# A recurrent FFN on one core: the normalisation at a batch change on ScalarE, the last update written into the x1 tile, the constant row added by POOL

## The diff under test

ScalarE normalises: the activation Identity with a scale and a bias, the bias being minus mean times scale, which VectorE computes once for all rows. It does so in the slot of the unit's first tanh, once the unit's last transposes and statistics of the old batch are done. VectorE's last update of a batch writes PSUM times a hundredth of the reciprocal deviation, plus the x1 tile, into the x1 tile. POOL adds the row `c_sum` to the x1 tile beforehand, in pieces of 128x256, four in each of steps 1 to 8 of a batch, and scales the last reciprocal deviations. The order of the tanh among ScalarE's operations is as it was.

```diff
--- before.py
+++ after.py
@@ -151,6 +151,8 @@
 
         g_hi = sb("g_hi", [P, GR, UT, CB, P], F32R)
         g_lo = sb("g_lo", [P, GR, UT, CB, P], F32R)
+        x_shift = sb("x_shift", [P, HALVES])
+        rstd_g = sb("rstd_g", [P, UNITS, UT])
         ps = ctx.enter_context(nc.psum_tensor("ps", [P, 8, 512], F32))
 
 
@@ -219,8 +221,10 @@
         f_sub = sem("g_hi_subtracted")
         f_lc = sem("g_lo_copied")
         f_mm = sem("product_done")
-        f_end = sem("last_state")
-        f_out = sem("out_ready")
+        f_sh = sem("x1_shift_ready")
+        f_n = sem("normalised")
+        f_rg = sem("last_rstd_scaled")
+        f_c = sem("constant_added")
         passed = {e: sem(f"passed_{e}") for e in ("sp", "dve")}
 
@@ -282,7 +286,7 @@
                         sp.dma_start(tiles(x1_sb, b % 2, u), unit(x1, b, u)).then_inc(f_ld[b % 2][u], 16)
                 if b >= 1:
                     for u in range(UNITS):
-                        sp.wait_ge(f_out, (b - 1) * UNITS + u + 1)
+                        sp.wait_ge(f_z, (b * STEPS - 1) * UNITS + u + 1)
                         sp.dma_start(unit(out, b - 1, u), tiles(x1_sb, (b - 1) % 2, u)).then_inc(f_st[u], 16)
             for u in range(UNITS):
                 sp.wait_ge(f_st[u], 16 * BATCHES)
@@ -348,26 +352,47 @@
 
             scan_slots(pool, HALVES, HBODY, (-8, 7, 8, 9), slot, peeled=2)
 
-            def slot(k, j, live):
-                if live(4) and (j - 4) % 2 == 1:
-
-                    n, u = k * UNITS + j - 4, (j - 4) % UNITS
-                    pair = slice(u - 1, u + 1)
-                    pool.wait_ge(f_bn, n + 1)
-                    nc.gpsimd.tensor_tensor(ve[:, pair], st[:, pair, :, 2],
-                                            eps_sum[:].rearrange("p (u t) -> p u t", t=UT),
-                                            ALU.add).then_inc(f_ve, 2)
-                    pool.wait_ge(f_ve, n + 1)
-                    nc.gpsimd.tensor_tensor(rstd[:, pair], ve[:, pair],
-                                            exponent[:].rearrange("p (u t) -> p u t", t=UT),
-                                            ALU.pow).then_inc(f_rs, 2)
-                if live(0):
-
-                    u = j % UNITS
+            def power(k, u, last_step):
+
+                n, pair = k * UNITS + u, slice(u - 1, u + 1)
+                pool.wait_ge(f_bn, n + 1)
+                nc.gpsimd.tensor_tensor(ve[:, pair], st[:, pair, :, 2],
+                                        eps_sum[:].rearrange("p (u t) -> p u t", t=UT),
+                                        ALU.add).then_inc(f_ve, 2)
+                pool.wait_ge(f_ve, n + 1)
+                nc.gpsimd.tensor_tensor(rstd[:, pair], ve[:, pair],
+                                        exponent[:].rearrange("p (u t) -> p u t", t=UT),
+                                        ALU.pow).then_inc(f_rs, 2)
+                if last_step:
+
+                    pool.wait_ge(f_rs, n + 1)
+                    nc.gpsimd.tensor_scalar(rstd_g[:, pair], rstd[:, pair], 1.0 / GAIN, None,
+                                            ALU.mult).then_inc(f_rg, 2)
+
+            def step_of_all(k, first=False, last=False, with_c=None):
+                for j in range(UNITS):
+                    if j % 2 == 1 and not (j < 4 and isinstance(k, int) and k == 0):
+                        power(k if j >= 4 else k - 1, (j - 4) % UNITS, last if j >= 4 else first)
                     pool.wait_ge(f_t, k * UNITS + j + 1)
-                    nc.gpsimd.tensor_tensor(state[:, u], state[:, u], th[:, j % TR], ALU.add).then_inc(f_u, 1)
-
-            scan_slots(pool, SLOTS, UNITS, (0, 4), slot)
+                    nc.gpsimd.tensor_tensor(state[:, j], state[:, j], th[:, j % TR], ALU.add).then_inc(f_u, 1)
+                    if with_c is not None and j % 2 == 0:
+
+                        buf, u = with_c
+                        t = x1_sb[:, buf, u, j // 2 * C:(j // 2 + 1) * C]
+                        nc.gpsimd.tensor_tensor(t, t, c_sum[:].unsqueeze(1), ALU.add).then_inc(f_c, 1)
+
+            for b in range(BATCHES):
+                first = b * STEPS
+                step_of_all(first, first=b > 0)
+                pool.wait_ge(f_n, (b + 1) * UNITS)
+                with pool.Fori(0, UNITS) as i:
+                    step_of_all(i + (first + 1), with_c=(b % 2, bass.ds(i, 1)))
+                with pool.Fori(first + 1 + UNITS, first + STEPS - 1) as k:
+                    step_of_all(k)
+                step_of_all(first + STEPS - 1, last=True)
+            for u in (5, 7):
+                power(BATCHES * STEPS - 1, u, True)
+
 
 
         @block.tensor
@@ -470,7 +495,7 @@
                     pe.wait_ge(f_lc, m0 + m + 1)
 
                     if not (isinstance(m0, int) and m0 + m < 2):
-                        pe.wait_ge(f_z, m0 + UNITS + m - 1)
+                        pe.wait_ge(f_z, m0 + m - 1)
                 parts = [(g, w, c) for c in range(CB) for g, w in ((g_hi, w_hi), (g_hi, w_lo), (g_lo, w_hi))]
                 for t in tiles:
                     for n, (g, w, c) in enumerate(parts):
@@ -573,7 +598,23 @@
 
             scan_slots(act, HALVES, HBODY, (-6, -4, -3, 0, 2, 5), slot, peeled=2)
 
-            def slot(k, j, live):
+            def normalise(b, u):
+
+                act.wait_ge(f_ld[b % 2][u], 16 * (b // 2 + 1))
+                if b == 0:
+                    act.wait_ge(f_sh, 1)
+                else:
+                    act.wait_ge(f_tp, (b * STEPS - 1) * UNITS + u + 1)
+                    act.wait_ge(f_bn, (b * STEPS - 1) * UNITS + u + 1)
+                for t in range(UT):
+                    tile = (b * UNITS + u) * UT + t
+                    last = nc.scalar.activation(state[:, u, t * C:(t + 1) * C],
+                                                x1_sb[:, b % 2, u, t * C:(t + 1) * C], ACT.Identity,
+                                                bias=x_shift[:, tile:tile + 1], scale=x_rstd[:, tile:tile + 1])
+                last.then_inc(f_n, 1)
+                act.wait_ge(f_n, b * UNITS + u + 1)
+
+            def slot(k, j, live, batch=None):
                 m0 = k * UNITS
                 if live(3):
 
@@ -599,12 +640,23 @@
                                          ACT.Copy).then_inc(f_lc, 1)
                 if live(0):
                     m = j
-                    act.wait_ge(f_z, m0 + m + 1)
+                    if batch is None:
+                        act.wait_ge(f_z, m0 + m + 1 - UNITS)
+                    else:
+                        normalise(batch, m)
                     freed(act, f_u, m0 + m - TR + 1)
                     nc.scalar.activation(th[:, m % TR], state[:, m % UNITS], ACT.Tanh,
                                          scale=1.0 / GAIN).then_inc(f_t, 1)
 
-            scan_slots(act, SLOTS, UNITS, (0, 2, 3), slot)
+            for b in range(BATCHES):
+                first = b * STEPS
+                for j in range(UNITS):
+                    slot(first, j, lambda l, s=first * UNITS + j: s >= l, batch=b)
+                with act.Fori(first + 1, first + STEPS) as k:
+                    for j in range(UNITS):
+                        slot(k, j, lambda l: True)
+            for j in range(3):
+                slot(BATCHES * STEPS, j, lambda l, j=j: l > j)
 
 
         @block.vector
@@ -767,15 +819,6 @@
             scan_slots(dve, HALVES, HBODY, (-8, -7, -3, 0, 1, 4, 7, 9), slot, peeled=2)
 
 
-            def normalise(b, u):
-
-                dve.wait_ge(f_ld[b % 2][u], 16 * (b // 2 + 1))
-                for t in range(UT):
-                    tile = (b * UNITS + u) * UT + t
-                    last = V.tensor_scalar(state[:, u, t * C:(t + 1) * C], x1_sb[:, b % 2, u, t * C:(t + 1) * C],
-                                           x_mv[:, tile, 0:1], x_rstd[:, tile:tile + 1], ALU.subtract, ALU.mult)
-                last.then_inc(f_z, 1)
-
             def rest(m0, m):
 
                 q, r = (m % 2) * 2, m % GR
@@ -804,12 +847,24 @@
                     last = V.scalar_tensor_tensor(state[:, u, t * C:(t + 1) * C],
                                                   ps[:, q + t // 2, t % 2 * C:(t % 2 + 1) * C],
                                                   rstd[:, u, t:t + 1], c_bc[:], ALU.mult, ALU.add)
-                return last
+                last.then_inc(f_z, 1)
+
+            def result(b, u):
+
+                m, q = ((b + 1) * STEPS - 1) * UNITS + u, 4 + (u % 2) * 2
+                dve.wait_ge(f_mm, m + 1)
+                dve.wait_ge(f_rg, b * UNITS + u + 1)
+                dve.wait_ge(f_c, (b + 1) * UNITS * UT)
+                for t in range(UT):
+                    y = x1_sb[:, b % 2, u, t * C:(t + 1) * C]
+                    last = V.scalar_tensor_tensor(y, ps[:, q + t // 2, t % 2 * C:(t % 2 + 1) * C],
+                                                  rstd_g[:, u, t:t + 1], y, ALU.mult, ALU.add)
+                last.then_inc(f_z, 1)
 
             dve.wait_ge(s_xrg, B)
             dve.wait_ge(s_xmc, B)
```

(22 more changed lines are left out.)

## The program it belongs to

```python
x = x + gnn(layernorm(x), adj, gnn_W, gnn_a)      # graph attention, 4 heads, elu
def step(h):
    h = h + 0.01 * tanh(h)
    h = h * sigmoid(h)
    h = layernorm(h, ln_w, ln_b)
    return h @ W.T + b
y = layernorm(x)
for _ in range(30):
    y = step(y)
out = x + y
```

## Where the time went without the edit

| what | value |
|---|---|
| median of three runs | 4564.87 us (4564.65 to 4568.33) |
| profiled execution, its own time | 4564.51 us |
| its span in the trace | 4562.7 us |
| TensorE (PE) busy | 4381.6 us, 96% |
| VectorE (DVE) busy | 4376.2 us, 96% |
| ScalarE (ACT) busy | 3693.7 us, 81% |
| POOL busy | 3468.6 us, 76% |
| mean granted TensorE clock | 0.976 |

### Its profile

One profiled execution on the slowest core, in us unless ns is written; L12 is line 12 of the kernel. 1 busy time (PEld: TensorE's weight loads), 2 busy tenths in 40 slices (PEclk: granted clock), 3 DMA queues, 4 the chain that ended last, 5 costly groups with the idle time before them and its releaser, 6 DMA issues.

```text
span 4562.7 us, 106915 instructions
## 1 busy us (share of the span) xinstructions
PE 4381.6 (96%) x36300; PEld 4272.5 (94%) x36300; DVE 4376.2 (96%) x9464; ACT 3693.7 (81%) x5634; POOL 3468.6 (76%) x2448
## 2 busy tenths in 40 slices
PE   7999996999999999999999989999999899999998
PEld 6888886999999998999999989999999899999998
DVE  7999997999999999999999999999999999999999
ACT  6888886888888877888888868888888688888886
POOL 2444444888888877888888868888888688888886
PEclk9999997999999999999999999999999899999999
DMA  2222223000000001000000020000000100000001
GB/s 62 70 69 70 70 69 118 1 0 0 0 0 0 0 14 60 0 0 0 0 0 0 0 74 0 0 0 0 0 0 0 37 0 0 0 0 0 0 0 37
DMA packets 87701, 85.50 MB, mean 19 GB/s; under 512 B 4720, under 2 KB 87536, under 8 KB 87664
## 3 DMA queue, kind: packets, MB, share of 16 engines
q1 hardware_dynamic: 87664, 85.08, 5.9%
HBM read 51.51 MB, written 33.55 MB: 19 GB/s over the span
## 4 chain that ended last, share of the span: by engine, by line
PE 83%; DVE 9%; issue 6%; ACT 1%; POOL 0%; DVEq 0%; DMA 0%; SPq 0%; POOLq 0%; ACTq 0%
PE ps L477 57%; PE ps L495 19%; PE ps L508 3%; DVE x_sb L669 3%; PE ps L424 2%; PE ps L459 1%; DVE x_st L730 1%; DVE state L775 1%; DVE g_st L739 1%; DVE x_sb L691 0%; DVE state L804 0%; DVE hn L714 0%; PE ps L412 0%; DVE mxl L689 0%; PE ps L401 0%
## 5 line engine op out<-in xcount | busy, mean ns | idle before, releaser
L368 POOL TENSOR_TENSOR state<-state,th 128x1024 f32<-128x1024 f32 x960 | 2311.7, 2408 | 499.6 <-ACT th L604 499.6
L477 PE MATMUL ps<-w_hi,g_hi 128*128 128x256 f32 x7680 | 2230.4, 290 | 2.8 <-DVE g_lo L784 2.8
L477 PE MATMUL ps<-w_lo,g_hi 128*128 128x256 f32 x7680 | 2147.4, 280 | 0.0
L477 PE MATMUL ps<-w_hi,g_lo 128*128 128x256 f32 x7680 | 2144.1, 279 | 0.0
L804 DVE SCALAR_TENSOR_TENSOR state<-ps,rstd,c_bc 128x256 f32<-128x256 f32 x3840 | 1585.9, 476 | 120.9 <-POOL rstd L361 111.6
L584 ACT ACTIVATE g_hi<-ps 128x1024 fp32r<-128x1024 f32 x960 | 988.3, 1029 | 700.0 <-PE ps L495 700.0
L477 PEld LDWEIGHTS ps<-w_hi,g_hi 128*128 128x128 f32 x7680 | 1456.6, 190 | 3.2 <-DVE g_lo L784 3.2
L477 PEld LDWEIGHTS ps<-w_lo,g_hi 128*128 128x128 f32 x7680 | 1457.6, 190 | 0.0
L477 PEld LDWEIGHTS ps<-w_hi,g_lo 128*128 128x128 f32 x7680 | 1454.4, 189 | 0.0
L794 DVE BATCH_NORM_STATS2 st<-state 128x6 f32<-128x512 f32 x1920 | 1256.2, 697 | 0.0
L495 PE MATMUL ps<-ident,state 128*128 128x128 f32 x7680 | 1016.5, 276 | 94.1 <-issue 57.4
(11 more groups left out here) (81 smaller groups left out, 2816.0 us busy)
## 6 DMA issues: line engine op xcount, KB each, us to landing
xin<-in_x SPq DMA_DIRECT2D x64, 256.0 KB, 2.7
xres<-in_x SPq DMA_DIRECT2D x64, 256.0 KB, 2.6
x_scratch<-xres SPq DMA_DIRECT2D x64, 256.0 KB, 2.2
x_sb<-x_scratch SPq DMA_DIRECT2D x32, 512.0 KB, 8.7
out<-x_sb SPq DMA_DIRECT2D x32, 512.0 KB, 2.9
gw<-in_L_gnn_W SPq DMA_DIRECT2D x1, 256.0 KB, 2.7
a_bc<-in_L_gnn_a SPq DMA_DIRECT2D x1, 256.0 KB, 4.1
adj_i<-in_adj SPq DMA_DIRECT2D x1, 256.0 KB, 4.3
```

The source lines that it names most:

```text
L368: nc.gpsimd.tensor_tensor(state[:, u], state[:, u], th[:, j % TR], ALU.add).then_inc(f_u, 1)
L477: last = nc.tensor.matmul(ps[:, q + t // 2, t % 2 * C:(t % 2 + 1) * C], g[:, r, t, c], w[:, c], start=(n == 0), stop=(n == len(parts) - 1))
```

## Measured

Run time stayed within half a per cent, down by 0.38%.

The changed kernel takes 4550.36 us (median of 7 runs, 4547.41 to 4554.08) against 4565.34 us before (7 runs): a ratio of 0.9962, 95% interval 0.9951 to 0.9974. It is faster by 15 us, where 61 us were forecast, and the time lies outside the forecast range.

What follows compares the result with a forecast made beforehand. TensorE was taken to set the pace within a batch, VectorE at a batch change. Savings of 53 us at three changes, 9 at the end and 7 at the start, less 8 for pieces, gave 61 us: 4504 us, range 4484 to 4534.

Steps and rivals of the forecast that it cites:

- the step on the constant's pieces: POOL, 32 steps: one piece per pair, about 0.65 us each; POOL has slack, delay mostly shifts phases, 8 us lost.
- The sign: Steady stretch before: VectorE already waits 0.3 us per pair for POOL's power, and the piece comes just ahead of it.
- The way to the other side: Steps with pieces: every piece lengthens its pair by its full 0.65 us, 83 us against 69, 4579 us; chance of slower 0.03.
- The batch changes: Three changes: ScalarE normalises at 4.9 us per unit against TensorE's 3.82; 17.7 us saved at each, 53 us.
- the extra POOL operation: At a batch change, ahead of the results: about 2 us of remaining cost, beside 9 us for ScalarE's pace.
- The end: Last batch: VectorE sheds 1.23 us in each of eight units, saving about 9 us.
- The start: Start of the kernel: ScalarE normalising unit by unit instead of 20.69 us of VectorE normalising first, saving 7 us.
- The prediction's sum of 69 us: Whole kernel: savings at the three batch changes, the end and the start, before 8 us lost to the pieces.

## Review

### Why the prediction was wrong

The forecast was 61 us faster (4504 us, range 4484 to 4534); the kernel became 15 us faster, 4550.36 us. The main cause is the step on the constant's pieces: the 128 small additions, four in each of 32 steps, by which POOL puts the constant row into the x1 tile. The prediction held that POOL has the slack for them and that the delay would mostly shift phases, 8 us in all. They cost 44 us by the traces, 46 us between the medians. With the pieces left out the kernel took 4504.48 us, and with all of them, moved from ahead of POOL's power (which gives the reciprocal deviations of a pair of units) to behind it, 4506.33 us. It is their place that costs, not their work.

- **The loop.** A unit is 512 rows, and a pair of units shares one power. The power of POOL is part of a closed round: power, VectorE's update, its `g_lo`, TensorE's transposes (this unit's, and in order the next unit's), ScalarE's copy, silu and tanh, POOL's even addition, and the power two pairs later. A step of eight units is two rounds. The steps with pieces last 31.94 us instead of 30.56 us, so a round with its piece of 0.75 us takes 15.97 us, and without it an estimated 15.22 us. Pieces half as wide, 0.47 us each, made steps of 31.34 us (4532.64 us in all), which gives 15.20 us. TensorE's own pace for the same four units is 15.28 us. A delay in a closed round comes back with every turn; it can't be a mere shift of phase unless the round has slack. This one had an estimated 0.07 us.
- **What misled.** POOL is busy for 86% of a steady stretch (135.29 of 156.5 us) and waits about 0.9 us per pair for the tanh (18.2 us, 20 times). The prediction says that POOL has the slack, and this is where POOL's idle time lay. But the piece came after this wait: the tanh arrives, POOL adds, and whatever stands between that addition and the power makes the round longer, however long POOL idled before. Work that POOL does before the tanh arrives fills the idle time instead. With the piece there, directly behind the odd unit's addition, the kernel took 4505.26 us with POOL busy 95% in those steps. The sign was there in the steady stretch of the kernel before: VectorE waited 0.27 us for the power, 20 times in 41 units, while TensorE was never idle. The loop and TensorE lay almost level. The prediction saw this wait and that the piece comes just ahead of it, and still put only 8 us on it. In the steps with pieces the wait grew to 0.60 us, 26 times in 53 units.
- **The way to the other side had the right place and the wrong price.** The prediction's strongest case against itself had each pair longer by its full piece, 0.65 us, and 4579 us. A piece takes 0.75 us, but a pair pays only 0.35 us of it, about half, since a round spans two pairs and meets one piece. Half of the pieces, in every second pair, cost as much as all of them, since they all fall into one of the two interleaved rounds: 4549.34 us. Half of them in neighbouring pairs, so that each round meets a piece every second time, took 4527.08 us.
- **The batch changes: the right mechanism, the number partly by luck.** ScalarE was to do the normalising and then set the pace of the change, and it did. 17.7 us were forecast as the saving at each, 17.4 us came (28.7 us down to 11.2 us), but two errors cancel in that. The normalising takes 2.07 us per unit, not 1.5, while the wait behind it, put at 0.2 us, hardly shows. A unit's turn on ScalarE is then 5.18 us, not 4.9, and 8 x (5.18 - 3.82) = 10.9 us, 2 us more than the 9 forecast, is nearly the whole remaining cost; the 2 us put on the extra POOL operation don't appear beside it. The 375 ns by which a quarter of it was sized belong to a copy without scale and bias tiles; the one with both takes 594 ns. The Trainium skill, "ScalarE: Activation LUTs", section "What ACT_TABLE_LOAD costs", gives 186 ns plus 0.833 ns per element and some 93 ns more for each pointer operand, an estimated 585 ns here. The trace agrees with it.
- **The end: right.** 9 us forecast, 8.4 us measured.
- **The start: wrong by 7 us.** 7 us were forecast as the saving of normalising unit by unit on ScalarE, and nothing came. VectorE's first update is only 2.3 us earlier (794.24 against 796.55 us), and ScalarE feeds a unit every 5.18 us, slower than the 3.82 us in which TensorE takes one, so that step 1 starts at 808.40 us against 808.33 us. The forecast priced the start by its first unit, not by its eighth. The prediction's sum of 69 us, before it took 8 us off for the pieces, is 62 us without these 7; the kernel without the pieces was 63.5 us faster. That this kernel's 4504.48 us meets the forecast of 4504 us is chance: the 7 us that didn't come and the 8 us that it didn't pay almost cancel.

The timeline of ScalarE in the first step of the first batch of the changed kernel shows that rate (start, duration; a unit is from one tanh to the next). ScalarE has no idle time in it:

```profile
793.81 1.06 ACT L648 ACTIVATE th<-state 128x1024 f32<-128x1024 f32 x1
794.78 1.00 ACT L625 ACTIVATE g_hi<-ps 128x1024 fp32r<-128x1024 f32 x1
795.68 1.05 ACT L630 ACTIVATE state<-state 128x1024 f32<-128x1024 f32 x1
796.63 0.37 ACT L637 ACTIVATE g_lo<-ps 128x256 fp32r<-128x256 f32 x1
796.89 2.08 ACT L611 ACTIVATE state<-x_sb,x_shift,x_rstd 128x256 f32<-128x256 f32 x4
799.00 1.06 ACT L648 ACTIVATE th<-state 128x1024 f32<-128x1024 f32 x1
```

### What to carry to other kernels

Before work is put on an engine that "has room", follow the waits around the loop that the engine stands in, and compare the loop's length with the pace of the busiest engine. Here POOL's room counted only where the added work ran into POOL's own wait: ahead of that wait it was free, and between the wait and the result that another engine needed it was paid for. The Trainium skill, "Perfetto Trace Analysis", section "Optimization Strategy", advises to take the gaps of the engine in question and find the semaphore that it waits on; that held here, where the 0.41 us gap ahead of TensorE's transposes led back through VectorE to POOL's power. The profile put most of these gaps down to no semaphore, so the wait had to be found in the code.

### What the runs showed of the hardware

POOL's f32 addition lies on one line at all three widths: 2406 ns for 1024 elements per partition, 747 ns for 256, 467 ns for 128, that is 2.16 ns per element and about 0.19 us beside it. The Trainium skill, "GPSIMD Engine Reference", section "Elementwise — side-by-side cycle accounting", has about 2.6 cycles per element at 1.2 GHz, an estimated 2.17 ns; the trace agrees. No slowing of VectorE by the extra POOL traffic was seen: one instruction of its update took 476 ns in the steps with the additions, also with POOL busy 95%, and 477 ns in the same window of the kernel before.
